# A fused attention and FP4 feed-forward block: the projection bias on GpSimd, a full-height down product, and an earlier weight scaling

**Trace summary.** One profiled execution on the slowest core, in us unless ns is written; L12 is line 12 of the kernel. 1 busy time (PEld: TensorE's weight loads), 2 busy tenths in 40 slices (PEclk: granted clock), 3 DMA queues, 4 the chain that ended last, 5 costly groups with the idle time before them and its releaser, 6 DMA issues. The chain is left out here.

```text
span 1304.2 us, 42767 instructions
## 1 busy us (share of the span) xinstructions
PE 1238.7 (95%) x18686; PEld 749.5 (57%) x18686; DVE 1137.9 (87%) x2186; ACT 710.2 (54%) x949; POOL 315.6 (24%) x372
## 2 busy tenths in 40 slices
PE   7998799999999999999999999999889999999998
PEld 4554256655655655656655555555346666666665
DVE  5787999999999999999999989999759888888884
ACT  2442066766767767767767767776632323233232
POOL 3553011021021021021021022012214333333332
PEclk9999899999999999999999999999779999999999
DMA  6789242143133133133133034001001111111100
GB/s 180 229 243 189 88 72 51 28 72 59 29 70 62 27 69 63 27 68 65 25 72 62 22 66 69 17 9 37 14 26 41 41 37 37 41 41 41 37 25 21
DMA packets 94360, 80.57 MB, mean 62 GB/s; under 512 B 37594, under 2 KB 82780, under 8 KB 94174
## 3 DMA queue, kind: packets, MB, share of 16 engines
q1 hardware_dynamic: 91002, 74.70, 25.3%
q10 hardware_dynamic: 3172, 3.15, 0.9%
HBM read 51.72 MB, written 26.08 MB: 60 GB/s over the span
## 5 line engine op out<-in xcount | busy, mean ns | idle before, releaser
L990 DVE TENSOR_REDUCE part_max<-banks 128x1 f32<-128x512 f32 (+3 forms) x1120 | 697.1, 669 | 43.1 <-PE banks L925 22.9
L1091 ACT ACTIVATE probs<-banks 128x1024 f32<-128x1024 f32 (+3 forms) x640 | 542.2, 895 | 247.5 <-PE banks L949 246.6
L920 PE MATMUL banks<-k_in,q_in 96*32 96x512 bf16 (+3 forms) x5120 | 445.0, 352 | 24.0 <-DVE part_max L990 20.2
L949 PE MATMUL banks<-q_in,k_in 99*32 99x512 bf16 (+3 forms) x5120 | 350.5, 351 | 2.4 <-DMA q_in<-neg_rows_dram 1.8
L902 PE MATMUL banks<-probs,v_in 128*32 128x256 f32 (+2 forms) x4608 | 340.8, 370 | 6.5 <-POOL probs L1135 6.0
L920 PEld LDWEIGHTS banks<-k_in,q_in 96*32 96x32 bf16 x5120 | 148.2, 95 | 145.5 <-DVE part_max L990 62.8
L949 PEld LDWEIGHTS banks<-q_in,k_in 99*32 99x32 bf16 x5120 | 137.5, 97 | 93.6 <-ACT probs L1091 8.3
L902 PEld LDWEIGHTS banks<-probs,v_in 128*32 128x32 f32 x4608 | 135.6, 110 | 88.0 <-POOL probs L1135 12.8
L1135 POOL TENSOR_SCALAR_AFFINE_SELECT probs<-probs 128x512 f32<-128x512 f32 x128 | 83.5, 652 | 411.0 <-ACT probs L1091 411.0
L1435 PE MATMUL banks<-spare,hqT 128*128 128x352 f32 x512 | 162.1, 470 | 2.1 <-ACT hqT L1420 2.1
L1435 PEld LDWEIGHTS banks<-spare,hqT 128*128 128x128 f32 x512 | 95.7, 192 | 61.0 <-issue 11.3
(11 more groups left out here) (124 smaller groups left out, 1001.8 us busy)
## 6 DMA issues: line engine op xcount, KB each, us to landing
q_in<-q_parts SPq DMA_DIRECT2D x48, 192.0 KB, 4.5
k_in<-k_parts SPq DMA_DIRECT2D x48, 192.0 KB, 5.0
q_parts<-spare SPq DMA_DIRECT2D x16, 384.0 KB, 5.4
k_parts<-spare SPq DMA_DIRECT2D x16, 384.0 KB, 6.0
v_rows<-spare SPq DMA_DIRECT2D x8, 512.0 KB, 6.9
v_stage<-v_rows SPq DMA_DIRECT2D x8, 512.0 KB, 4.3
inv_rep<-inverse_sums SPq DMA_DIRECT2D x128, 32.0 KB, 2.1
y_cols<-o_sb SPq DMA_DIRECT2D x128, 32.0 KB, 1.7
```

What stands on the lines that cost most here:

```text
L920: mm = pe.matmul(banks[c:c + STRIP, bank, at:at + keys], q_in[0:KR, first + i, q0 + c:q0 + c + STRIP], k_in[0:KR, first + i, j * GT:j * GT ...
L949: mm = pe.matmul(sT[c:c + STRIP, h, lo:GT], k_in[:, buf * QUAD + h, kt * P + c:kt * P + c + STRIP], q_in[:, buf * QUAD + h, qb * GT + lo:( ...
L990: dve.reduce_max(part_max[:, qb % 2, h0:h0 + nh, t, j:j + 1], banks[:, bank, 0:nh * keys].rearrange("p (h k) -> p h k", h=nh), AX.X).then_ ...
L1091: act.activation(probs[:, s % 2, 2 * p:2 * p + 2, lo:GT], sT[:, 2 * p:2 * p + 2, lo:GT], ACT.Exp)\
```

**Starting point.**

| what | value |
|---|---|
| median of 3 runs | 1302.91 us (1302.31 to 1304.71) |
| profiled execution | 1305.96 us, span 1304.2 us |
| TensorE busy (PE) | 1238.7 us, 95% |
| VectorE busy (DVE) | 1137.9 us, 87% |
| ScalarE busy (ACT) | 710.2 us, 54% |
| GpSimd busy (POOL) | 315.6 us, 24% |
| one feed-forward tile, from one gate product to the next | 1100.97 to 1111.20 us |
| first matmul of attention | starts at 117.15 us |

**Task.**

```python
x = L0_attn_x                                    # (2, 2048, 256)
h = _layernorm(x) * (1 + ca) + sa
x = x + ga * _L0_attn_ref(h, ...)                # 16 heads, causal; ends in y @ w_proj + b_proj
h = _layernorm(x) * (1 + cb) + sb
x = x + gb * _L0_ffn_ref(h, ...)
...
def _L0_ffn_ref(x, w_gate, w_up, w_down):        # 256 -> 704 -> 256
    gate = fp4_linear(x, w_gate)                 # both operands rounded to FP4 in blocks of 16
    y = fp4_linear(x, w_up)
    h = _silu(gate) * y
    return fp4_linear(h, w_down)
```

**Change tried.** The gated projection bias is added to x by GpSimd, in place, after x has landed, and VectorE waits for that add and not for the load. The one-row product of the bias is gone. The sixth piece of the down product has 128 rows; its lower 64 weights are set to zero once by VectorE, and the activations there were already zero. In the front the scaling of a weight piece goes from the end of a group to behind the moments.

```diff
                 if n + 2 < N:
                     take_moments(n + 2)
+                if n >= 2:
+                    weight_scale(n - 2)
                 for what, m in ORDER:
                     if what == "first":
                         first_rest(n, m)
                 if n == 1:
                     fold(1)
                 take_v(n)
-                if n >= 2:
-                    weight_scale(n - 2)
...
-            pool.memset(ones[:], 1.0).then_inc(consts, 1)
...
+                if (t := tile(s, par, 1)):
+                    n, b = t
+                    pool.wait_ge(x_in[b], 16 * turn(n, b))
+                    pool.tensor_tensor(xt[:, b, :], xt[:, b, :], gab[:, b, :], ALU.add).then_inc(x_biased, 1)
                 if (t := tile(s, par, 5)):
                     n, b = t
                     pool.wait_ge(q2["rounded"], n + 1)
...
         def _(dve):
+
+            dve.memset(wdT_g[IW[NK - 1]:P, :, NK - 1, :], 0.0).then_inc(consts, 1)
...
-                    dve.wait_ge(x_in[b], 16 * turn(n, b))
+                    dve.wait_ge(x_biased, n + 1)
                     dve.tensor_tensor(x2_of(n), banks[:, 1, 0:C], xt[:, b, :], ALU.add).then_inc(x2_ok, 1)
...
                     for k in range(CT):
-                        pe.matmul(banks[:, 1, 0:C], yT[:, b, k, :], wproj_g[:, b, k, :], start=(k == 0), stop=False)
-                    pe.matmul(banks[:, 1, 0:C], ones[:], gab[0:1, b, :], start=False, stop=True).then_inc(proj_mm, 1)
+                        mm = pe.matmul(banks[:, 1, 0:C], yT[:, b, k, :], wproj_g[:, b, k, :], start=(k == 0),
+                                       stop=(k == CT - 1))
+                    mm.then_inc(proj_mm, 1)
...
-                    for k, w in enumerate(IW):
+                    for k in range(NK):
...
-                        mm = pe.matmul(banks[:, 7, 0:C], h2T[0:w, k, :], wdT_g[0:w, b, k, :],
+                        mm = pe.matmul(banks[:, 7, 0:C], h2T[:, k, :], wdT_g[:, b, k, :],
                                        start=(k == 0), stop=(k == NK - 1))
                     mm.then_inc(down_mm, 1)
```

More of the change, by code:

```diff
@@ L1188, in ffn_phase @@
         xt, yT = kept["xt"], kept["yT"]
-        ones = sb("ones3", [1, P])
         x2 = sb("x2", [P, NTILE, C])
@@ L1203, in ffn_phase @@
         out_sb = sb("out_sb", [P, 2, C])
-        y_in, x_in = kept["y_in"], kept["x_in"]
+        y_in, x_in, x_biased = kept["y_in"], kept["x_in"], sem("x_biased")
         out_done = [sem(f"out_done{i}") for i in range(2)]
```

**Estimate beforehand.** TensorE was taken to set the feed-forward pace, with VectorE close behind. A gain of 0.95 us for 32 tiles, about 30 us, plus 3 us in the front gave 1303 - 30 - 3 = 1270 us, range 1262 to 1282.

**Effect.** The edit hardly moved the run time (-0.39%).

| what | before | after |
|---|---|---|
| median of 12 runs each, us | 1303.13 (1301.61 to 1306.30) | 1298.58 (1297.11 to 1302.14) |
| ratio | 1 | 0.9961, 95% interval 0.995 to 0.9973 |
| span of the profiled execution, us | 1304.2 | 1299.6 |
| first matmul of attention starts at, us | 117.15 | 125.02 |
| first product of the feed-forward stage starts at, us | 959.75 | 968.98 |

The kernel became faster by 0.4%, where 2.5% was forecast: 4.6 us and not 33. By the starts in the table the front became 7.9 us longer, attention 1.4 us (842.6 to 844.0), and the feed-forward stage 13.8 us shorter. The 0.56 us of a steady tile would make 17.9 us over 32 tiles, but the first tiles of the stage gained nothing: from the third gate product to the fifth it took 20.46 us before and 20.76 after.

What follows compares the result with a forecast made beforehand.

Steps and rivals of the forecast that it cites:

- TensorE's side: Feed-forward tile: without the one-row bias product and the changes of height, TensorE needs 9.14 us instead of 10.24, 1.10 less.
- The add on GpSimd falls ... where it is idle: Feed-forward tile: the add fits between GpSimd's root and second scaling, x having landed long before; no cost was counted.
- The way to the other side: Feed-forward: extra GpSimd work delays the root or slows VectorE by over 1.2 us a tile, giving 1306 us; slower 0.02.
- normalising comes earlier; attention can begin 2 to 4 us sooner: Front: the weight scaling, moved ahead of the first rests, runs while VectorE would wait for TensorE; 3 us counted.

**Why the prediction was wrong.**

**The main cause.** The forecast was 1270 us and the measurement 1298.6, because two things were taken as free that are not. First, the bias add on GpSimd: with it left out the kernel took 1284.2 us, so it costs 14.4 us. It reads SBUF while VectorE runs the first instruction of the normalising, which grows from 485 to 914 ns, 32 times. Second, the weight scaling's new place: with it put back alone the kernel took 1290.2 us, so it costs 8.4 us where a gain of 3 was counted. By the intervals of the ratios the first figure is sure to some 3 us and the second to some 4. No run had both undone; by the sum of the two it would be 1298.6 - 14.4 - 8.4 = 1275.8 us, an estimate from these runs and within the range that was given.

**TensorE's side was right, its size a little low.** The step: dropping the one-row bias product and the piece of 64 rows frees 1.10 us of 10.24 per tile. Measured from start to start, the gate and up pieces fell from 4.93 to 4.73 us, the down product from 2.79 to 2.59, the two turns from 0.37 to 0.22, and the 0.62 us of the bias went: 1.17 us. The full-height down product alone, on the kernel before, gave 1293.1 us for 1304.4 of the kernel before beside it, and a tile of 9.84 us. That rows of zeros are cheaper than a change of height was the sound part of the forecast.

**The step that failed in the tile: "The add on GpSimd falls ... where it is idle".** GpSimd was idle there, and so the add cost GpSimd nothing. It was put at nothing for VectorE too, without asking what VectorE does in that time, though VectorE was to need 9.03 us of its own, only 0.11 less than TensorE. With the change it needs 9.67, of which the add makes 0.43 to 0.46. Three runs tell the cause apart. Without the add the instruction took 485 ns and the tile 9.21 us. With zeros written in its place, as long (0.73 us) and over the same instruction, it took 485 ns as well, and the kernel 1285.7 us: so it is GpSimd's reading, and not its being busy, that slows this instruction. With the add behind GpSimd's second scaling of a tile that instruction was free, but a small scaling of maxima grew from 0.19 to 0.44 us, and the kernel took 1291.8 us. The way to the other side that the forecast named, GpSimd slowing VectorE's own operations, was this mechanism; the add made 0.43 us of it per tile and not over 1.2, so that it took 14.4 us of the gain and did not turn it into a loss.

The Trainium skill, "SBUF — State Buffer", section "SBUF: two separate sides", says that GpSimd shares a pair of ports with VectorE, which a VectorE instruction needs in a two-port mode, or with two inputs in SBUF against a GpSimd operation that reads SBUF. The trace agrees in who is touched: the normalising instruction, with two inputs in SBUF, is slowed by the add (914 ns) and not by the fill (485 ns). By that rule the later one is blocked until the other ends; here it lost 0.43 us to an add of 0.72 us that had begun 0.07 us earlier, and ended 0.29 us behind it, less than such a block would make by these spans (0.65 us).

**A second collision came with the wait that went.** VectorE used to stand 1.20 us ahead of the output add; in that time GpSimd finished its first scaling. Without the wait VectorE reaches its first rounding earlier, that scaling is still running, and the rounding takes 689 ns for 465. This is left even without the add: 9.03 + 0.22 gives 9.25 us, and 9.21 were measured. No run took this collision away, so that its price is a sum and not shown: without the add GpSimd's root, which comes behind that scaling, ended only 0.03 us before normalising began, and by these rows a shorter rounding would have left VectorE waiting for it.

**The step that failed in the front: "normalising comes earlier; attention can begin 2 to 4 us sooner".** Attention began 7.9 us later. The scaling was to run where VectorE would wait, ahead of the rests; but those waits took 15.4 us before and 15.5 after, so nothing was filled. VectorE sets the pace in the front, and the scaling had stood where two other engines needed the time: during it x landed and GpSimd finished its subtractions. After the change the moments wait 7.7 us for x instead of 3.3, and normalising, which now runs beside the subtractions, takes 15.7 us instead of 12.7. With the scaling between normalising and the moments the wait fell to 2.9 us, normalising stayed slow at 16.7 us, attention began 4.6 us earlier than with the whole change, and the kernel took 1295.1 us, 3.5 less: the wait is a real part of the loss. How much of the rest is the slow normalising stays open; in VectorE's rows it is 3.0 us of the 7.9. The row that the forecast took for a gain, the last scaling ending at 116.8 us, was read as an end to be cut, and not as one of six scalings, three of which stood between the issue of a load of x and the moments that use it. After the change such a load was issued at 58.58 us and x was there at 63.40, 4.8 us later.

**What to carry to other kernels.**

When work goes to an engine that is idle, look at what the busy engines do at that moment: an add on GpSimd that reads SBUF was free in its own row of the profile and cost VectorE 0.43 us of every tile. When work is moved out of a gap, list what else ran in the gap, loads in flight and operations of other engines, since in-order work between an issue and its use hides the load. And before counting a gain of TensorE, write down what the next engine needs per tile with its instructions as they will lie, not as they lie now.

**What the runs showed of the hardware.**

A change of height between products of f32 has a price of its own: a piece of 64 rows among pieces of 128 cost 0.40 us per tile (0.20 in its own group, 0.20 in the next), although it streams the same 256 columns. In the trace of the kernel before, TensorE's weight load stood idle for 0.33 us at each of these two changes; with the full height it did not.

In these traces it depends on both instructions whether VectorE is slowed beside GpSimd. Instructions with two inputs in SBUF were slowed beside an operation that reads SBUF (914 ns for 485, and 689 for 465), and not beside a fill of zeros (485 ns). The front's normalising, with one tensor as input, was slowed beside both: of four instructions one took 1149 ns beside the subtractions, and in the kernel before one of an early group took 1119 ns beside a fill of 0.95 us, where the others took some 400. The scaling of 44 maxima, also with one input, took 0.44 us instead of 0.19 beside the add. Not slowed, beside GpSimd's first scaling, were the output add with one input in PSUM (0.41 us, 0.42 before) and the first step of the moments (0.42 us, as before); nor was a maximum over 704 columns (0.89 us), which lies beside GpSimd's second scaling before and after.
